# Cross-attention block with a split-precision feed-forward layer on eight cores: the first pair's first layer taken block by block with 128 columns, its first block from slot 39 on, and w1 staged in buffers of its own

## The chip, the cores and the metric

The kernel runs on all eight cores of one Trainium2 chip. Each core has five engines that run side by side: TensorE (PE; its weight loads are shown apart as PEld), VectorE (DVE), ScalarE (ACT), GpSimd (POOL) and SyncE (SP), which here only issues DMAs. The batch of 16 sequences is divided so that each core computes two, with no exchange between cores. The metric is the device time in microseconds (us) of the slowest core; lower is better.

## The reference, cut to what matters

```python
def reference(x, ctx, g_xattn, g_ffn, w1, b1, w2, b2):      # x, ctx: (16, 512, 512) f32
    # 16 heads of 32, window |i - j| <= 128, keys = values = ctx, queries = layernorm(x)
    s = einsum("bhnd,bhmd->bhnm", heads(layernorm(x)), heads(ctx)) / sqrt(32)
    s = s * local_mask + NEG * (1 - local_mask)
    x = x + tanh(g_xattn) * merge(softmax(s) @ heads(ctx))
    h  = relu(layernorm(x) @ w1.T + b1)                      # w1: (2048, 512)
    y  = q(h, 4, 3) @ q(w2, 4, 3).T + q(b2, 5, 10)           # q: rounded to a small float format
    return x + tanh(g_ffn) * q(y, 5, 10)
```

## The kernel before

A core's 1024 rows are 8 blocks of 128 rows (n = 0..7, four to a sequence). Everything is laid out on one clock of **slots** t = -30 .. 185. For each slot every engine has a list of what it issues, and the engines meet only in semaphores. An engine works through its own list in order, so what it waits for holds back everything behind it.

Attention takes one head per slot: block n, head h has its scores in slot 16n + h. In slot t PE computes the scores of head t (`s_bank`, L878), from which DVE takes the row maxima (L649). Eight slots later PE computes the transposed scores (`t_bank`, L839), ACT applies the exponential (L499), and POOL cuts the window's corners with one or two selects per four heads (L442). PV products (L899) and row sums (L912) follow every fourth slot, 16 slots after the scores. From the fourth block on ACT also computes a second exponential per head for the sums (L510), in place of L912. PE waits for ACT's exponential of two slots earlier before it writes a `t_bank`, and for DVE's maximum of two slots earlier before it writes an `s_bank`. In slots up to 39 PE also issues one filler matmul per slot whose result nobody reads (L847).

Keys and queries reach PE as pairs of 16-bit numbers. For block n the split is made by ACT and POOL (`k_split` L427, `q_split` L449), transposed by PE (L753), packed by DVE (`packed_k` L562), and brought to its rows by four DMAs on SP's queue (L368 for keys, L378 for queries). Scores of block 2 (slot 32) are the first to need the keys of block 3, so they wait until those four DMAs have landed.

The feed-forward layers run on pairs of blocks (`ffn`, L780), four pairs of 32 slots each from `FFN_AT` = 54 on. The first layer of a pair takes 24 slots: for each of 16 tiles f of w1 there are 12 matmuls with 256 columns (both blocks of the pair), 8 per slot (L798), and then one ACT activation `hq` (L476) that reads the bank. Two banks alternate, so tile f+2 waits for the activation of tile f. The second layer takes 8 slots (L813). The normalised block n is ready for it (`xt_hi` L522, `xt_lo` L623) in slot 16n + 36.

w1 comes in 16 pieces of 256 KB. SP issues piece f (L389) once the stage that it reuses is free (piece f-4 done by POOL), ACT rounds it to `w_hi` in slot 8 + 4f (L516), and POOL subtracts to get `w_lo` in the two slots behind it (L462). The four stages are parts of `hq` and `y16`, which are not yet in use then. In slots 16 to 19 SP also issues the second sequence's x and ctx, eight DMAs of 256 KB (L382, L383).

Of the kernel before, what the change touches and what calls it, by code (L numbers as in the profile page):

```python
# [19 lines left out]
ACT = mybir.ActivationFunctionType  # L20
F32 = mybir.dt.float32
# [5 lines left out]
P = 128  # L27
# [5 lines left out]
DC = 4  # L33
# [3 lines left out]
HALF = 2  # L37
# [6 lines left out]
W1_STAGES = 4  # L44
# [27 lines left out]

FFN_AT = HEADS * (HALF - 1) + XT_AT + 2
FFN1_RATE, FFN2_RATE = 8, 4

WARM_UP = {K_HI_AT: 7, QT_AT + 1: 3}
FILLED = range(40)
W1_AT, W1_STEP = 8, 4
W2_AT, W2_STEP = FFN_AT - 4, 2
BULK_AT = 16  # L80

# [28 lines left out]
def flamingo_block(nc, x, ctx_in, g_xattn, g_ffn, w1t, b1t, w2t, b2, picks, out):  # L110
# [12 lines left out]
    def due(t, at):  # L123

        return [n for n in range(BLOCKS) if t == HEADS * n + at]

    def ffn1_done_at(s, f):

        return FFN_AT + FFN_SLOTS * s + (3 * DC * (f + 1) - 1) // FFN1_RATE

    def ffn2_done_at(n):

# [24 lines left out]
    with ExitStack() as stack:  # L157
        def sb(name, shape, dt):
            return stack.enter_context(nc.sbuf_tensor(name, shape, dt))
# [19 lines left out]
        packed_q = sb("packed_q", [P, PAIRS, P], F16)  # L179
        w1_hi = sb("w1_hi", [P, DC, F], F16)  # L180
        w1_lo = sb("w1_lo", [P, DC, F], BF16)
        w2_q = sb("w2_q", [P, FT, D], F8)
        xt_hi = sb("xt_hi", [P, DC, 2, HALF, P], F16)
        xt_lo = sb("xt_lo", [P, DC, 2, HALF, P], F16)
# [125 lines left out]


        def w1_stage(f):
            i = f % W1_STAGES
            quarter = FT // 4
            buffer = (hq[:, (i + 1) * quarter:(i + 2) * quarter].rearrange("p f s t -> p (f s t)") if i < 3
                      else y16[:].rearrange("p t d -> p (t d)"))
            return buffer.bitcast(F32).rearrange("p (c o) -> p c o", c=DC)

        def w2_stage(k):
            return y[:, k % 2, :]  # L320
# [146 lines left out]
        def _(act):  # L467
            for t in CLOCK:

                for s in range(HALVES):  # L470
                    for f in range(FT):
                        if t == ffn1_done_at(s, f) + 1:
                            act.wait_ge(ffn1_done, s * FT + f + 1)
                            if s == 0 and f in (FT // 4, FT // 2, 3 * FT // 4):
                                act.wait_ge(w1_lo_done, 2 * (FT - W1_STAGES + 4 * f // FT))
                            nc.scalar.activation(hq[:, f, s % 2, :], f_bank[(f + 1) % 2][:, 0:HALF * P], ACT.Relu,  # L476
                                                 bias=b1_sb[:, f:f + 1], saturate=False).then_inc(hq_done, 1)
                if t == 12:
# [39 lines left out]
                for n in due(t, XT_AT):  # L518
                    act.wait_ge(xT_done, n + 1)
                    if n >= 2 * HALF:  # L520
                        act.wait_ge(ffn1_done, FT * (n // HALF - 1))
                    nc.scalar.activation(xt_of(xt_hi, n), m_bank[:].rearrange("p (c t) -> p c t", c=DC),  # L522
                                         ACT.Copy).then_inc(xt_hi_done, 1)

# [192 lines left out]
        def _(pe):  # L717
# [62 lines left out]
            def ffn(t, part):  # L780

                s, n = divmod(t - FFN_AT, FFN_SLOTS)
                if not 0 <= s < HALVES:
                    return
                if n < FFN1_SLOTS:
                    for k in range(part * FFN1_RATE // 2, (part + 1) * FFN1_RATE // 2):
                        f, i = divmod(n * FFN1_RATE + k, 3 * DC)
                        if i == 0:
                            if f == 0:
                                pe.wait_ge(xt_lo_done, HALF * (s + 1))  # L790
                            if s == 0:
                                pe.wait_ge(w1_lo_done, 2 * (f + 1))
                            if f >= 2:
                                pe.wait_ge(hq_done, s * FT + f - 1)
                            elif s > 0:
                                pe.wait_ge(y16_done, HALF * (s - 1) + f + 1)
                        w, xt = ((w1_hi, xt_hi), (w1_hi, xt_lo), (w1_lo, xt_hi))[i // DC]
                        last = nc.tensor.matmul(f_bank[(f + 1) % 2][:, 0:HALF * P], w[:, i % DC, f * P:(f + 1) * P],  # L798
                                                xt[:, i % DC, s % 2].rearrange("p t c -> p (t c)"),
                                                start=(i == 0), stop=(i == 3 * DC - 1))  # L800
                        if i == 3 * DC - 1:
                            last.then_inc(ffn1_done, 1)
                else:
                    tb, n = divmod(n - FFN1_SLOTS, FFN2_SLOTS)
                    for k in range(part * FFN2_RATE // 2, (part + 1) * FFN2_RATE // 2):
                        f = n * FFN2_RATE + k
                        if f == 0 and tb == 0:
                            pe.wait_ge(hq_done, s * FT + FT - 1)
                        if s == 0 and tb == 0:
                            pe.wait_ge(w2_done, f + 1)  # L810
                        if f == FT - FFN2_RATE and tb == 0:
                            pe.wait_ge(hq_done, (s + 1) * FT)
                        last = nc.tensor.matmul(f_bank[(tb + 1) % 2][:], hq[:, f, s % 2, tb * P:(tb + 1) * P], w2_q[:, f, :],  # L813
                                                start=(f == 0), stop=(f == FT - 1))
                    if f == FT - 1:
# [137 lines left out]
```

## Time and profile before

| | us |
|---|---|
| time, median of 3 runs | 248.5 (246.19 to 249.17) |
| the profiled execution's own time | 247.14 |
| its span (slowest core, core 3) | 245.4 |
| its other cores | 242.4 to 245.2 |

On core 3, the scores of these slots start at: slot 16 at 29.36 us, slot 32 at 46.50, slot 39 at 55.47, slot 44 at 60.52, slot 48 at 66.23, slot 54 at 76.02, slot 64 at 94.12, slot 70 at 104.14, slot 78 at 115.30, and the last one, slot 127, at 187.49. The rest of the span is feed-forward work.

The profiled execution's own time is 1.74 us over its span. A page of the profile gives the busy time per engine, which is an average; the chain of waits, which is followed back from the last instruction, tells which engine set the end in each stretch. In the chain, an engine's rows are as long as the step to the next piece, so they show the spacing of instructions and not their full latency.

### The profile page before, as it was taken

The numbers are of one execution on the slowest core, as the hardware profiler recorded it, in microseconds if no ns is written. First come the engines' busy times: TensorE is split into PE (matmuls) and PEld (weight loads), VectorE is DVE, ScalarE is ACT, GpSimd is POOL, SyncE is SP. The second block draws the span as 40 slices with busy tenths as digits, with TensorE's granted clock in tenths as the row PEclk, the third lists the DMA queues.
The fourth block names the chain that finished last, engine by engine and source line by source line (L and its number), as shares of the span: only waits on it lengthen the run. The fifth ranks groups of instructions, "written<-read, shape, count | busy, mean of one in ns | idle before, by whom it ended". The sixth has DMA issues, their size and how long they took to land.

```text
span 245.4 us, 6670 instructions; the slowest of 8 cores (242.4 to 245.4 us)
## 1 busy us (share of the span) xinstructions
PE 221.7 (90%) x2548; PEld 167.3 (68%) x2548; DVE 148.2 (60%) x458; ACT 153.4 (63%) x421; POOL 88.4 (36%) x140
## 2 busy tenths in 40 slices
PE   6469889987977999799989999999999999999993
PEld 5425546755855888688558888875788886588851
DVE  1688677778667457577988696569756403800022
ACT  3524777588586777877867889888688631033310
POOL 7114749359666844492513122113212110000000
PEclk9756999999997999999999999999999999999999
DMA  6984689713643744137212300000110000110002
GB/s 140 243 195 118 167 199 336 175 45 85 142 135 82 223 126 120 45 100 194 52 45 77 80 22 0 3 0 3 43 47 3 4 0 0 45 43 3 0 0 85
DMA packets 12191, 21.01 MB, mean 86 GB/s; under 512 B 2240, under 2 KB 2240, under 8 KB 12160
## 3 DMA queue, kind: packets, MB, share of 16 engines
q1 hardware_dynamic: 12160, 20.59, 31.3%
q8 instruction: 20, 0.33, 0.6%
q14 instruction: 11, 0.09, 0.1%
HBM read 13.38 MB, written 2.10 MB: 63 GB/s over the span
## 4 chain that ended last, share of the span: by engine, by line
PE 73%; ACT 8%; DVE 7%; DMA 4%; issue 3%; POOL 3%; SPq 1%; ACTq 0%; DVEq 0%
PE f_bank L798 34%; PE f_bank L813 10%; PE o_bank L899 7%; PE t_bank L839 7%; PE s_bank L878 5%; PE m_bank L777 3%; DMA ctx_sb<-in_ctx 2%; ACT probs_t L499 2%; PE m_bank L753 2%; PE t_bank L912 2%; DVE stats L689 2%; DVE masked L649 1%; ACT queries L503 1%; ACT xt_hi L522 1%; DMA keys<-packed_k 1%
## 5 line engine op out<-in xcount | busy, mean ns | idle before, releaser
L649 DVE CUSTOM_DVE_ANT_0 masked<-s_bank,mask 128x256 f32<-128x256 f32 (+1 forms) x128 | 61.6, 488 | 27.5 <-PE s_bank L878 25.5
L499 ACT ACTIVATE probs_t<-t_bank 128x256 f32<-128x256 f32 (+1 forms) x128 | 54.7, 434 | 3.1 <-PE t_bank L839 2.6
L476 ACT ACTIVATE hq<-f_bank,b_sb 128x256 fp8e4<-128x256 f32 x64 | 30.3, 474 | 40.3 <-PE f_bank L798 40.2
L442 POOL TENSOR_SCALAR_AFFINE_SELECT probs_t<-probs_t 128x512 f32<-128x512 f32 x48 | 30.4, 650 | 60.8 <-ACT probs_t L499 60.7
L510 ACT ACTIVATE masked<-masked,nbias 128x256 f32<-128x256 f32 (+1 forms) x80 | 44.2, 553 | 1.1 <-DVE nbias L649 1.1
L839 PE MATMUL t_bank<-queries,keys 128*128 128x128 f16 x320 | 39.4, 221 | 5.3 <-ACT queries L503 4.3
L878 PE MATMUL s_bank<-keys,queries 96*128 96x256 f16 (+1 forms) x128 | 39.9, 312 | 3.5 <-DVE nmax L649 1.7
L798 PE MATMUL f_bank<-xt_hi,w_lo 128*128 128x256 f16 x256 | 39.0, 275 | 0.0
L798 PE MATMUL f_bank<-xt_hi,w_hi 128*128 128x256 f16 x256 | 38.9, 275 | 0.1
L798 PE MATMUL f_bank<-xt_lo,w_hi 128*128 128x256 f16 x256 | 38.9, 275 | 0.0
L839 PEld LDWEIGHTS t_bank<-queries,keys 128*128 128x128 f16 x320 | 24.3, 98 | 21.1 <-ACT probs_t L499 10.7
L813 PE MATMUL f_bank<-w_q,hq 128*128 128x512 fp8e4 x128 | 31.5, 378 | 0.0
L798 PEld LDWEIGHTS f_bank<-xt_hi,w_hi 128*128 128x128 f16 x256 | 25.0, 98 | 3.9 <-DVE xt_lo L623 0.6
L798 PEld LDWEIGHTS f_bank<-xt_hi,w_lo 128*128 128x128 bf16 x256 | 25.1, 99 | 3.6 <-issue 0.2
L798 PEld LDWEIGHTS f_bank<-xt_lo,w_hi 128*128 128x128 f16 x256 | 25.0, 98 | 3.5 <-issue 0.2
L899 PE MATMUL o_bank<-probs_t,ctx_sb 128*32 128x128 f32 x640 | 24.1, 277 | 0.0
L619 DVE TENSOR_TENSOR y<-f_bank,b_q 128x512 f16<-128x512 f32 x8 | 5.5, 690 | 25.5 <-PE f_bank L813 25.5
L899 PEld LDWEIGHTS o_bank<-probs_t,ctx_sb 128*32 128x32 f32 x640 | 15.5, 109 | 6.6 <-issue 4.2
L813 PEld LDWEIGHTS f_bank<-w_q,hq 128*128 128x128 fp8e4 x128 | 12.5, 98 | 10.3
L878 PEld LDWEIGHTS s_bank<-keys,queries 96*128 96x128 f16 x128 | 13.1, 102 | 7.6 <-DVE nmax L649 4.9
L847 PE MATMUL f_bank<-ident 128*128 128x512 f16 x40 | 17.4, 434 | 0.0
L462 POOL TENSOR_TENSOR w_lo<-hq,w_hi 128x256 bf16<-128x256 f32 x24 | 16.2, 686 | 0.0
(85 smaller groups left out, 285.5 us busy)
## 6 DMA issues: line engine op xcount, KB each, us to landing
y<-in_L_ffn_w SPq DMA_DIRECT2D x20, 256.0 KB, 3.5
hq<-in_L_ffn_w SPq DMA_DIRECT2D x12, 256.0 KB, 3.9
ctx_sb<-in_ctx SPq DMA_DIRECT2D x8, 256.0 KB, 7.0
x<-in_x SPq DMA_DIRECT2D x8, 256.0 KB, 7.0
out_y<-y SPq DMA_DIRECT2D x8, 256.0 KB, 2.0
queries<-packed_q SPq DMA_DIRECT2D x14, 128.0 KB, 2.6
keys<-packed_k SPq DMA_DIRECT2D x12, 128.0 KB, 2.9
queries<-packed_q SPq DMA_DIRECT2D x14, 64.0 KB, 2.1
```

The lines of the kernel that those rows point to most:

```text
L442: nc.gpsimd.affine_select(out=corner, in_=corner, compare_op=ALU.is_ge, fill=0.0, base=0, pattern=[[0, GRP], [-1 if before else 1, P]], ch ...
L462: nc.gpsimd.tensor_tensor(w1_lo[w1_tile(f)][:, rows], w1_stage(f)[:, rows], w1_hi[w1_tile(f)][:, rows], ALU.subtract).then_inc(w1_lo_done, 1)
L476: nc.scalar.activation(hq[:, f, s % 2, :], f_bank[(f + 1) % 2][:, 0:HALF * P], ACT.Relu, bias=b1_sb[:, f:f + 1], saturate=False).then_inc( ...
L499: nc.scalar.activation(probs_t[:, u % PROBS, h % GRP, 0:width * P], tile[:, 0:width * P], ACT.Exp, scale=SCALE).then_inc(expt_done, 1)
L510: nc.scalar.activation(scaled, scaled, ACT.Exp, bias=nbias[:, m:m + 1], scale=-1.0, accum_out=sums[:, n, h:h + 1]).then_inc(exp_done, 1)
L649: nc.vector.tensor_tensor_reduce(masked[:, m % 3, 0:width * P], tile[:, 0:width * P], mask[:, col:col + width * P], scale, BIG, ALU.add, A ...
L798: last = nc.tensor.matmul(f_bank[(f + 1) % 2][:, 0:HALF * P], w[:, i % DC, f * P:(f + 1) * P], xt[:, i % DC, s % 2].rearrange("p t c -> p ...
L813: last = nc.tensor.matmul(f_bank[(tb + 1) % 2][:], hq[:, f, s % 2, tb * P:(tb + 1) * P], w2_q[:, f, :], start=(f == 0), stop=(f == FT - 1))
L839: last = nc.tensor.matmul(tile[:, j * P:(j + 1) * P], keys[:, lo + j, place(h), :], queries[:, n % QUERIES, place(h), :], start=True, stop ...
L847: nc.tensor.matmul(f_bank[1][:], ident16[:], ident16[:].unsqueeze(1).broadcast_to([P, 4, P]), start=True, stop=True)
L878: nc.tensor.matmul(tile[:, 0:width * P], queries[0:ROWS, n % QUERIES, place(h), :], keys[0:ROWS, lo:lo + width, place(h), :], start=True, ...
L899: last = nc.tensor.matmul(o_bank[h4 * DH:(h4 + 1) * DH, g * P:(g + 1) * P], ctx_sb[n // BLK][:, lo + j, at:at + DH], probs_t[:, u % PROBS, ...
```

## The change

- The first layer of the first pair (blocks 0 and 1) is done block by block. There are 2 x 16 steps of 12 matmuls with 128 columns in place of 16 steps of 12 with 256 columns, and 32 activations `hq` of 128 columns in place of 16 of 256.
- In slots 39 to 53 PE issues 6 of these matmuls per slot (90, all of block 0). In slots 54 to 77 it issues the other 294, 12 or 13 per slot, where 8 with 256 columns stood. The other three pairs are as before.
- The filler matmul of slot 39 is gone, since its bank is now in use.
- w1 has four stages of its own (`w1_raw`), and a piece is taken every three slots (`W1_STEP` = 3): the last `w_hi` is in slot 53 and not 68. ACT's three waits for the old stages are gone.

```diff
-FILLED = range(40)
-W1_AT, W1_STEP = 8, 4
+EARLY_AT, EARLY_RATE = XT_AT + 3, 6
+FILLED = range(39)
+W1_AT, W1_STEP = 8, 3
...
+    EARLY = EARLY_RATE * (FFN_AT - EARLY_AT)
+    SINGLE = HALF * FT * 3 * DC
+    def single_upto(t):
+        if t <= EARLY_AT:
+            return 0
+        if t <= FFN_AT:
+            return EARLY_RATE * (t - EARLY_AT)
+        return min(SINGLE, EARLY + (SINGLE - EARLY) * (t - FFN_AT) // FFN1_SLOTS)
...
+                for i in range(HALF * FT):
+                    if t == single_done_at(i) + 1:
+                        tb, f = divmod(i, FT)
+                        act.wait_ge(ffn1_done, i + 1)
+                        nc.scalar.activation(hq[:, f, 0, tb * P:(tb + 1) * P], f_bank[(i + 1) % 2][:, 0:P], ACT.Relu,
+                                             bias=b1_sb[:, f:f + 1], saturate=False).then_inc(hq_done, 1)
-                            if s == 0 and f in (FT // 4, FT // 2, 3 * FT // 4):
-                                act.wait_ge(w1_lo_done, 2 * (FT - W1_STAGES + 4 * f // FT))
...
+                if t < FFN_AT + FFN1_SLOTS:
+                    first, last_one = single_upto(t), single_upto(t + 1)
+                    middle = (first + last_one) // 2
+                    for o in range(*((first, middle), (middle, last_one))[part]):
+                        step, i = divmod(o, 3 * DC)
+                        tb, f = divmod(step, FT)
+                        if i == 0:
+                            if f == 0:
+                                pe.wait_ge(xt_lo_done, tb + 1)
+                            if tb == 0:
+                                pe.wait_ge(w1_lo_done, 2 * (f + 1))
+                            if step >= 2:
+                                pe.wait_ge(hq_done, step - 1)
+                        w, xt = ((w1_hi, xt_hi), (w1_hi, xt_lo), (w1_lo, xt_hi))[i // DC]
+                        last = nc.tensor.matmul(f_bank[(step + 1) % 2][:, 0:P], w[:, i % DC, f * P:(f + 1) * P],
+                                                xt[:, i % DC, 0, tb, :], start=(i == 0), stop=(i == 3 * DC - 1))
+                        if i == 3 * DC - 1:
+                            last.then_inc(ffn1_done, 1)
+                    return
```

The order of instructions shows where this moves work. On SP's queue, ahead of the four DMAs that bring the keys of block 3 (`keys<-packed_k`), this stands before the change, from the last pair but one of the bulk loads of x and ctx on (L389 are pieces of w1):

```order
L389 DMA hq<-in_L0_ffn_w1 128x512 [waits w1_lo_done]
L382 DMA x1_1<-in_x 128x512
L383 DMA ctx_sb1<-in_ctx_1024 128x512
L389 DMA y16<-in_L0_ffn_w1 128x512 [waits w1_lo_done]
L368 DMA keys<-packed_k 64x1024 [waits k_packed]
L368 DMA keys<-packed_k 32x1024
```

And this stands there now (L406 are the pieces of w1, L385 the keys):

```order
L399 DMA x1_1<-in_x 128x512
L400 DMA ctx_sb1<-in_ctx_1024 128x512
L406 DMA w1_raw<-in_L0_ffn_w1 128x512 [waits w1_lo_done] x3
L385 DMA keys<-packed_k 64x1024 [waits k_packed]
L385 DMA keys<-packed_k 32x1024
```

Pieces 8 and 9 of w1 now stand ahead of the keys of block 3. Piece 8 stood behind them before, and piece 9 further behind. Each waits for a `w_lo` of POOL.

On POOL, from the step `rstd1` of block 4 (slot 36) to the split of its queries (slot 42), this stands before:

```order
L435 TENSOR_TENSOR rstd1<-veps1,mhalf 128x1 [waits veps1_done]
L442 AFFINE_SELECT probs_t<-probs_t 128x4x128 [waits expt_done]
L442 AFFINE_SELECT probs_t<-probs_t 128x4x128
L462 TENSOR_TENSOR w1_lo<-y16,w1_hi 128x2x128 [waits w1_hi_done] x2
L442 AFFINE_SELECT probs_t<-probs_t 128x4x128 [waits expt_done]
L442 AFFINE_SELECT probs_t<-probs_t 128x4x128
L462 TENSOR_TENSOR w1_lo<-hq,w1_hi 128x2x128 [waits w1_hi_done]
L449 TENSOR_TENSOR q_split<-norm1,q_split 128x16x32 [waits q_hi_done]
```

And now:

```order
L452 TENSOR_TENSOR rstd1<-veps1,mhalf 128x1 [waits veps1_done]
L459 AFFINE_SELECT probs_t<-probs_t 128x4x128 [waits expt_done]
L459 AFFINE_SELECT probs_t<-probs_t 128x4x128
L479 TENSOR_TENSOR w1_lo<-w1_raw,w1_hi 128x2x128 [waits w1_hi_done] x3
L459 AFFINE_SELECT probs_t<-probs_t 128x4x128 [waits expt_done]
L459 AFFINE_SELECT probs_t<-probs_t 128x4x128
L479 TENSOR_TENSOR w1_lo<-w1_raw,w1_hi 128x2x128 [waits w1_hi_done]
L466 TENSOR_TENSOR q_split<-norm1,q_split 128x16x32 [waits q_hi_done]
```

Four subtractions of w1 stand between the two, where three stood.

On PE, slots 54 and 55 had this before (from the first matmul of the first layer on):

```order
L798 MATMUL f_bank<-xt_hi,w_hi 128x256 [waits w1_lo_done,xt_lo_done]
L798 MATMUL f_bank<-xt_hi,w_hi 128x256 x3
L798 MATMUL f_bank<-xt_lo,w_hi 128x256 x4
L839 MATMUL t_bank<-queries,keys 128x128 [waits sums_copied,expt_done]
L839 MATMUL t_bank<-queries,keys 128x128 x2
L878 MATMUL s_bank<-keys,queries 128x256 [waits max_done]
L798 MATMUL f_bank<-xt_hi,w_lo 128x256 x4
L798 MATMUL f_bank<-xt_hi,w_hi 128x256 [waits w1_lo_done]
L798 MATMUL f_bank<-xt_hi,w_hi 128x256 x3
```

And now, in the same slots:

```order
L818 MATMUL f_bank<-xt_lo,w_hi 128x128 x2
L818 MATMUL f_bank<-xt_hi,w_lo 128x128 x4
L818 MATMUL f_bank<-xt_hi,w_hi 128x128 [waits hq_done,w1_lo_done]
L818 MATMUL f_bank<-xt_hi,w_hi 128x128 x3
L818 MATMUL f_bank<-xt_lo,w_hi 128x128 x2
L877 MATMUL t_bank<-queries,keys 128x128 [waits sums_copied,expt_done]
L877 MATMUL t_bank<-queries,keys 128x128 x2
L916 MATMUL s_bank<-keys,queries 128x256 [waits max_done]
```

Between two scores there are now 12 matmuls of 128 columns where there were 8 of 256. A wait for ACT's `hq` comes with every 12th matmul, as in the other pairs, which is now about once per slot.

## Rows read from the trace of the kernel before

**Rows 1.** The page: span, and the granted clock in 40 slices of the span.
```profile
span 245.4 us, 6670 instructions; the slowest of 8 cores (242.4 to 245.4 us)
PEclk9756999999997999999999999999999999999999
```

**Rows 2.** Spans and mean granted clock of the cores.
```profile
core 0: 245.2 us, clock 0.976
...
core 7: 243.6 us, clock 0.968
```

**Rows 3.** Chain of waits in slots 54 to 61: start, length of the step, what.
```profile
76.29 0.88 PE f_bank L798 x8
...
86.42 0.11 PE t_bank L839 x2
86.53 0.11 PE s_bank L878
...
87.52 0.45 PE m_bank L753 x8
```

**Rows 4.** Busy time by stretch: PE, PEld, DVE, ACT, POOL, clock, DMA share, GB/s.
```profile
32.00:46.00 14.00, 12.56 (x184) 8.68 (x184) 10.39 (x34) 10.87 (x27) 9.38 (x14) 1.00 0.98 270
...
55.50:61.30 5.80, 4.53 (x79) 3.16 (x80) 4.65 (x15) 4.79 (x12) 5.80 (x10) 1.00 0.33 89
61.30:68.30 7.00, 6.74 (x140) 5.69 (x141) 5.01 (x15) 3.45 (x8) 4.12 (x7) 1.00 0.65 147
68.30:76.00 7.70, 4.09 (x74) 2.79 (x72) 5.22 (x19) 7.49 (x22) 3.88 (x6) 1.00 0.48 145
76.00:97.00 21.00, 21.00 (x277) 17.98 (x277) 12.46 (x44) 14.14 (x45) 13.34 (x22) 0.92 0.51 140
97.00:104.00 7.00, 5.77 (x68) 4.63 (x65) 4.16 (x17) 6.52 (x21) 3.54 (x6) 1.00 0.13 40
```

**Rows 5.** Chain of waits ahead of the transposes of slot 44.
```profile
58.21 1.17 POOL probs_t L442 x2
59.38 0.63 POOL w_lo L462
60.02 1.13 POOL q_split L449
...
61.28 0.61 PE m_bank L753 x8
```

**Rows 6.** PE in time order, start of slot 32: core 0, then core 7.
```profile
46.30 0.32 PE L878 MATMUL s_bank<-keys,queries 96*128 96x384 f16 x1 [0.70 <-DMA keys<-packed_k]
...
46.36 0.32 PE L878 MATMUL s_bank<-keys,queries 96*128 96x384 f16 x1 [0.62 <-DMA keys<-packed_k]
```

**Rows 7.** SP's queue on core 3 in time order; landing of the keys' DMAs.
```profile
38.66 2.34 SPq L368 DMA_DIRECT2D keys<-packed_k  x4
...
DMA to landing us min/median/max: 4.5/4.5/5.8
```

**Rows 8.** ACT in 76 to 97 us by form: count, busy, mean ns, idle before.
```profile
L499 ACT ACTIVATE probs_t<-t_bank 128x256 f32<-128x256 f32 x9 | 3.4, 379 | 0.0
L476 ACT ACTIVATE hq<-f_bank,b_sb 128x256 fp8e4<-128x256 f32 x7 | 3.3, 474 | 4.8 <-PE f_bank L798 4.8
L516 ACT ACTIVATE w_hi<-hq 128x512 f16<-128x512 f32 x3 | 1.9, 627 | 0.0
...
L490 ACT ACTIVATE sums_t<-t_bank 128x128 f32<-128x128 f32 x2 | 0.5, 274 | 0.9 <-PE t_bank L839 0.9
```

**Rows 9.** Chain of waits in 97 to 104 us, ACT's spacing.
```profile
97.83 0.49 ACT masked L510 x2
...
99.60 0.36 ACT hq L476
99.96 0.27 ACT probs_t L499
```

**Rows 10.** The page, part 5: a group of weight loads, count, busy, mean ns, idle before.
```profile
L839 PEld LDWEIGHTS t_bank<-queries,keys 128*128 128x128 f16 x320 | 24.3, 98 | 21.1 <-ACT probs_t L499 10.7
```

## Prediction: what the change does to the time

> **What bounds the kernel now.** I read the cores' spans first, then the chain of waits, then the busy time by stretch, and for the DMAs the order in time of SP's queue. The reader is to see in each who sets the time in which stretch.
>
> The slowest cores are 3 and 0 at 245.4 and 245.2 us; core 7 follows at 243.6 [rows 1, 2]. The profiled execution took 247.14 us, 1.74 more than its span. The median of the runs shown is 248.5, so the profiled execution lies 1.4 us under it and inside their range.
>
> In the feed-forward stretch from slot 54 on, the chain is PE alone up to 97 us: PE is busy for 21.0 of 21.0 us [rows 4]. A slot's eight matmuls with 256 columns take 0.88 us there, 110 ns each [rows 3]. The mean granted clock of 76 to 97 us is 0.92 [rows 4]: some 3.4 of the 21 us (0.08 / 0.5) ran at the lower level, 1.2 GHz. PE was busy all the time, so core 3 lost half of that, about 1.65 us. What went before was a quiet PE: busy for 4.09 of 7.70 us from 68.3 on, while ACT was busy for 7.49 [rows 4]. Core 7's span is shorter by 1.8, and I take it, from its span alone, as a core that the low clock did not hit in this stretch.
>
> Ahead of slot 54 the engines take turns. From 55.5 to 61.3 us POOL is busy without a gap, 5.80 of 5.80 us [rows 4], and its `q_split` releases PE's transposes in slot 44 [rows 5]. From 61.3 to 68.3 PE has 6.74 of 7.00. From 68.3 to 76.0 it is ACT. Ahead of slot 32 it is a DMA: on cores 0 and 7 PE stands idle for 0.70 and 0.62 us until the keys of block 3 have landed [rows 6]. On core 3 PE gets there at the same moment. The DMA engines are 98% busy from 32 to 46 us, at 270 GB/s [rows 4], with the second sequence's bulk loads.
>
> **The matmuls.** Eight transposes of 128 columns, each with its own weights, take 0.45 us: 56 ns each [rows 3]. I take 56 for the new matmul. It has the same shape (128 rows, 128 columns, 16 bit, a weight load for each). In slots 54 to 77 PE then issues 294 x 56 = 16.5 us of first layer, where 192 x 110 = 21.1 stood: 4.6 us less, 0.19 per slot. In slots 39 to 53 it issues 90 x 56 = 5.0 us more, 0.34 per slot. In all, PE's work stays nearly the same. It is only moved into a stretch that has room.
>
> The Trainium skill speaks against this. "TensorE: Matmul & The Clock Gate", section "Back-to-back issue gap", gives about 81 ns per matmul of 128 columns for a sustained stream of weight loads and matmuls, and 56 only for the matmul by itself. By 81 ns slots 54 to 77 would hold 23.8 us of first layer and not 16.5, an estimate, and the change would lose. The row of eight transposes, which is such a stream, shows 56.
>
> **What of the 4.6 us is kept.** A plain slot on PE is 0.11 + 0.11 + 0.88 = 1.10 us now [rows 3] and 0.91 then. ACT's plain slot is an exponential at 0.27, a second one with its sum at 0.49, and `hq` [rows 9]. The `hq` of 256 columns is spaced 0.36. Between 128 and 256 columns ACT's activations differ by 379 - 274 = 105 ns [rows 8], so I take 0.26 for 128 columns. One stands in each slot now, two in three slots before. That makes 1.02 us for ACT against 1.00 before: in plain slots ACT is slower than the new PE slot, and it catches up in the slots with PV products. Over 76 to 104 us (slots 54 to 69) ACT is busy for 14.14 + 6.52 = 20.7 of 28 us [rows 4]. It loses the last four `w_hi` (4 x 0.63 = 2.5, [rows 8]) and gains 16 x 0.37 - 10.7 x 0.47 = 0.9. That is 19.1 us of the 23.3 that would be left (28 less 16 x 0.19 and 1.65), or 82%. So most of the gain holds, not all. From 97 to 104 us ACT sets the pace already (6.52 of 7.00), and there only the missing `w_hi` helps. Bounds: 4.6 if ACT never holds PE up; 0.08 x 24 = 1.9 if every slot runs at ACT's 1.02. I take **-3.6**, nearer the upper end because of the 82%.
>
> **The clock.** In slots 39 to 53 the new work is 0.34 us per slot. The filler of slots up to 39 is one matmul of 512 columns, about 0.22 us at the spacing above, and under it no slice between 25 and 68 us shows a lower clock [rows 1]. So I expect the low stretch in slots 54 to 56 to go on the cores that have it: **-1.65** on cores 0 and 3, and 0 on core 7. Bounds 0 and -1.65.
>
> **The keys of block 3.** Pieces 8 and 9 of w1 now stand on SP's queue ahead of the four DMAs of these keys. Piece 9 waits for POOL's second `w_lo` of piece 5. In the trace the keys are issued from 38.66 to 40.5 us, and the last lands 5.8 us after its issue [rows 7]. POOL's list up to that `w_lo`, counted from 36.6 us: two `w_lo` (1.3), a select (0.6, half of a pair's 1.17), two `w_lo` (1.3) [rows 5]. It ends at 39.8, and with the issue of piece 9 (0.6, a quarter of the keys' 2.34) the keys start at 40.4, 1.8 late. Counted by bytes, two pieces are 512 KB ahead of them, and at 270 GB/s [rows 4] that is 1.9 us as well. These two are the same delay seen twice, not a sum. The slots behind slot 32 all follow in order, as PE's list does. Bounds: 0 if the queue has drained by then, 3.5 if both add up and nothing overlaps. I take **+1.9**.
>
> **POOL ahead of slot 44.** Four `w_lo` now stand between the `rstd` of block 4 and its `q_split`, three before. POOL has no gap there [rows 4], and one takes 0.63 us [rows 5]. PE waits for it, with the PV products of slot 44 and everything else behind. **+0.6**. If POOL has a head start, 0.
>
> **PE from slot 44 to 48.** In this stretch PE has no room: 6.74 of 7.00 us. Slots 45 to 48 are added with 4 x 0.34 = 1.35. Some of it falls into a wait for the exponential: **+1.1**, bounds 0.3 and 1.7. Slots 39 to 44 lie beside POOL, where PE is busy for 4.53 of 5.80, much of it latency, so 5 x 0.34 is covered; without that cover it would be 1.7. **ACT from 68.3 to 76 us** gets about two more `hq` in its chain, 2 x 0.26: **+0.5**, bounds 0 and 1.2 (with one more `w_hi`). Its `w_hi` are as many as before there. Nothing is added to DVE. The stages of w1 themselves cost nothing, and neither do the three waits that go: they name pieces that were done by then.
>
> **Sum.** Core 3: -3.6 - 1.65 + 1.9 + 0.6 + 1.1 + 0.5 = -1.15, so a span of 244.2. Core 7 has no clock term: +0.5, so 244.1. The slowest core ends at about 244.2, and the execution takes 244.2 + 1.74 = 246.0, 1.1 less than its own 247.14. Set against the median of 248.5 the same step gives 247.4. I say **246.8**, between the two.
>
> **Rivals.**
> *A, the losses ahead of slot 54 are mostly hidden.* For it: DVE and POOL run ahead while PE waits for the keys, so the delays overlap and don't add up. Against it: POOL's busy stretch without a gap. Then only 1 us is lost, and 4.4 is kept: core 3 at -5.0 (240.4), core 7 at -3.4 (240.2). Time 242.1, and 243.5 on the median's scale, at the edge of 2%.
> *B, slower: the keys of block 3 come later than I think.* If the two delays add up, slot 32 starts 3.5 us late and not 1.9. For it: the queue is 98% busy, and SP holds everything behind piece 9's wait. The others' terms stand, so the sum is +0.45: 247.6, or 248.9. It decides from a delay of 3.05 us on.
> *C, ACT holds PE up in each slot.* Each step waits for the `hq` of two steps back, and there are twice as many steps. Only 1.9 of the 3.6 is then kept, the sum is +0.55, and the time 247.7, or 249.1. Against it: the 82%.
> *D, the stream of 128 columns runs at more than 56 ns.* A weight load takes 98 ns [rows 10] and must hide behind a matmul half as long as before. Half hidden, at 77 ns, PE needs 294 x 21 = 6.2 us more in slots 54 to 77 and up to 1.9 more before them: +5 to +7 in all, so 253. It decides from 60 ns on (1.15 / 294 = 4 ns more). Against it: the eight transposes, whose loads are as long.
> *E, the low clock stays or only moves* to where it hits a busy PE. Then cores 0 and 3 keep 1.65, and the time is 247.7.
>
> **How the numbers follow.** The forecast (within 1.5 us of its sum) has 0.48, A 0.22, B 0.12, C 0.10, D 0.03, E 0.05. The time is that of the forecast. The range of 8 in 10 reaches from near A's upper scale to past C's: 243.3 to 250.3. Cases A and B to E lie on both sides; the forecast's own range is 245.3 to 248.3. Faster by over 2% (under 243.5, about what a measurement of this kernel can tell from no change) takes half of A: 0.12. Slower by over 2% (over 253.5) takes D and a tail of B: 0.04. Within: 0.84.
>
> **What would show it.** On core 3, or whichever is slowest: (1) the eight matmuls' chain row at 0.45 for 8 of the new form, 56 ns each; (2) slots 54 to 78 shorter by 3.6 + 1.65 than the 39.3 us of now; (3) granted clock 1.0 from 60 to 240 us on all cores; (4) the keys' last DMA landed at about 48, and slot 32 released by it; (5) slots 32 to 44 longer by 0.6 with POOL's `q_split` as the releaser, and 44 to 54 longer by 1.6. It is wrong if slot 32 starts as before, if PE's rows in slots 54 to 69 show waits for ACT of over 1 us in sum more than I allow, or if the new matmuls are spaced at 70 ns or more.

## The result and the profile after

The changed kernel takes 250.75 us (median of 4 runs, 249.88 to 278.83), the kernel before 247.83 (4 runs, 246.19 to 249.17). The ratio is 1.0101 with a 95% interval of 1.0059 to 1.0143: it is about 1% slower. (In the execution of 278.83 us four cores had a mean granted clock of 0.82 to 0.86; the ratio leaves it out.) I forecast 246.8 us, a little faster, with a range from 243.3 to 250.3. The time lies above the range, and on the other side of no change.

The page and the cores' spans, as in [rows 1] and [rows 2]:

```profile
span 248.8 us, 7066 instructions; the slowest of 8 cores (242.7 to 248.8 us)
PEclk9756999979999799999999999999999999999999
```
```profile
core 0: 245.3 us, clock 0.970
...
core 3: 248.8 us, clock 0.957
...
core 6: 246.7 us, clock 0.972
core 7: 245.9 us, clock 0.976
```

The span grew from 245.4 to 248.8 us. The clock row now has a low slice near 50 us, which was not there before, beside the one near 80.

Since each slot has one score matmul on PE, its start times cut the span into the same pieces in every kernel. This table gives the length of each piece in us, as the difference of two such starts (the last one ends with the span). "Typical" is the median over the eight cores, those with a low clock included.

| slots | 0-16 | 16-32 | 32-39 | 39-44 | 44-48 | 48-54 | 54-64 | 64-70 | 70-78 | 78-127 | 127-end |
|---|---|---|---|---|---|---|---|---|---|---|---|
| before, typical | 15.08 | 17.58 | 8.97 | 5.05 | 5.71 | 9.79 | 16.48 | 10.03 | 11.15 | 72.18 | 57.89 |
| after, typical | 15.20 | 19.52 | 8.97 | 6.70 | 6.04 | 10.69 | 14.71 | 9.20 | 9.64 | 72.20 | 57.88 |
| before, core 3 | 14.96 | 17.14 | 8.97 | 5.05 | 5.71 | 9.78 | 18.11 | 10.02 | 11.16 | 72.19 | 57.90 |
| after, core 3 | 15.18 | 20.48 | 10.32 | 6.70 | 6.04 | 11.05 | 14.72 | 9.20 | 9.64 | 72.18 | 57.90 |

Slots 54 to 78 are shorter by 4.1 us (37.6 to 33.55 without a low clock). Slots 39 to 54 are longer by 2.6 (20.55 to 23.12), and slots 16 to 32 by 1.9. On core 3 the last is 3.3, slots 32 to 39 are 1.35 longer, and its slot 0 starts 1.0 us later (15.4 and 14.4 us). That start is scatter: over the eight cores it lies from 12.5 to 14.4 us before, from 13.1 to 15.4 after, and from 12.3 to 15.7 in the kernels below.

**The gain is there.** The chain of waits of core 0, which now holds the twelve matmuls of a slot where eight stood in [rows 3]:

```profile
82.01 0.67 PE f_bank L818 x12
82.68 0.17 PE t_bank L877 x3
82.84 0.11 PE s_bank L916
```

That is 56 ns each, next to 110 for the larger ones. In slots 54 to 63 the chain of this core is PE's. From 98.5 to 105.3 us, in slots 64 to 69, it is ACT's for the most part, with an `hq` in each slot:

```profile
103.48 0.27 ACT probs_t L520
103.76 0.48 ACT masked L531 x2
104.24 0.26 ACT hq L491
```

**Slot 32 comes late, for two reasons beside each other.** First the chain of core 0 up to it, as [rows 5] but for the earlier stretch:

```profile
36.93 1.45 POOL w_lo L479 x2
38.38 0.59 POOL probs_t L459
38.97 1.28 POOL w_lo L479 x2
40.27 0.33 SPq L406
40.64 0.47 SPq L385
...
42.45 7.07 DMA keys<-packed_k
```

POOL's two pairs of `w_lo` release SP, SP issues piece 9 and then the keys, and the last of the keys' DMAs takes 7.07 us. Before, this core issued them from 37.6 us on, 24.7 us behind the start of its slot 0; now it is from 40.6 us on, 26.2 behind it. PE waits for them, as in [rows 6] (timeline of PE, core 0):

```profile
49.66 0.32 PE L916 MATMUL s_bank<-keys,queries 96*128 96x384 f16 x1 [1.07 <-DMA keys<-packed_k]
```

On each of the eight cores slot 32 starts 0.13 to 0.15 us behind the landing of the last of these DMAs. But PE waited only 1.07 us there, and the slots ahead of it had been late already. ACT's row in time order shows the second reason:

```profile
45.01 0.63 ACT L537 ACTIVATE w_hi<-w_raw 128x512 f16<-128x512 f32 x1 [2.26 <-DMA w_raw<-in_L_ffn_w]
```

ACT stood idle for 2.26 us in slot 29 until piece 7 of w1 had landed behind the bulk loads. The exponential of slot 29 is queued behind that `w_hi`, and PE needs it for slot 31. Before, piece 7 was due in slot 36.

On core 3, the slowest, both are larger. The last DMA of the keys takes 7.42 us, where [rows 7] had 5.8. ACT waits 3.27 us for piece 7, and PE's long wait comes from there, in slot 31; for the keys themselves PE then waits only 0.22 us. The chain's row, then ACT and PE in time order:

```profile
43.51 7.42 DMA keys<-packed_k
```
```profile
46.92 0.63 ACT L537 ACTIVATE w_hi<-w_raw 128x512 f16<-128x512 f32 x1 [3.27 <-DMA w_raw<-in_L_ffn_w]
```
```profile
48.15 0.34 PE L877 MATMUL t_bank<-queries,keys 128*128 128x128 f16 x3 [1.93 <-ACT probs_t L520]
```

A smaller part of slots 16 to 32 is neither. Slots 16 to 29 take 14.19 us before and 14.71 after, on every core, ahead of both waits.

**Slots 39 to 44 are longer by 1.65 us.** The chain of core 0:

```profile
58.97 0.34 PE f_bank L818 x6
...
59.88 0.34 PE f_bank L818 x6
...
62.55 0.34 PE f_bank L818 x6
...
63.27 0.35 PE f_bank L818 x6
63.65 0.37 ACT hq L491
...
65.64 0.34 PE f_bank L818 x6
65.98 0.45 PE m_bank L774 x8
```

The chain runs through the early matmuls. POOL's `q_split`, which stood in it before [rows 5], no longer does.

**The low clock moved.** Before, the clock fell on seven of eight cores between 70 and 78 us. On cores 0, 2 and 3 that was in slot 54, and slots 54 to 64 took 18.1 us and not 16.5. On four others it was in slot 52, and cost nothing that the pieces show. Now it falls on four cores from 75 to 81 us on, all in slot 52, where slots 48 to 54 take 11.0 us and not 10.4. And it falls on cores 3 and 6 at 50 us, around the start of slot 32 (51.1 us on core 3). Core 3 by stretch, columns as in [rows 4]:

```profile
46.00:50.00 4.00, 2.07 (x20) 1.79 (x19) 1.07 (x5) 3.03 (x7) 1.62 (x3) 1.00 1.03 226
50.00:54.00 4.00, 3.78 (x58) 2.54 (x56) 3.40 (x10) 0.62 (x2) 0.90 (x2) 0.57 0.42 110
```

PE is busy for half of the first stretch, which holds the 1.93 us of its wait, and in the next one the mean granted clock is 0.57. Slots 32 to 39 take 10.3 us on these two cores and 8.97 on the other six.

### The profile page after: what moved, and what is told of

Same layout as the page of the kernel before. It is cut to its first block, busy times and chain, and to the rows that moved or that the text cites. A ratio compares the mean times of both kernels' runs of the same rounds, so it can differ in the third digit from the quotient of the medians.

```text
span 248.8 us, 7066 instructions; the slowest of 8 cores (242.7 to 248.8 us)
## 1 busy us (share of the span) xinstructions
PE 223.2 (90%) x2739; PEld 171.6 (69%) x2739; DVE 150.6 (61%) x458; ACT 156.3 (63%) x437; POOL 88.5 (36%) x140
## 4 chain that ended last, share of the span: by engine, by line
PE 72%; DMA 7%; DVE 7%; ACT 6%; issue 3%; POOL 2%; SPq 2%; DVEq 0%; ACTq 0%
PE f_bank L836 25%; PE f_bank L851 10%; PE o_bank L937 8%; PE f_bank L818 7%; PE t_bank L877 6%; PE s_bank L916 5%; DMA keys<-packed_k 4%; PE m_bank L798 3%; DMA ctx_sb<-in_ctx 3%; PE t_bank L950 2%; PE m_bank L774 2%; SPq L385 2%; DVE masked L670 1%; ACT probs_t L520 1%; DVE stats L710 1%
## 5 line engine op out<-in xcount | busy, mean ns | idle before, releaser
L497 ACT ACTIVATE hq<-f_bank,b_sb 128x256 fp8e4<-128x256 f32 x48 | 22.7, 474 | 30.8 <-PE f_bank L836 30.7
L836 PE MATMUL f_bank<-xt_hi,w_hi 128*128 128x256 f16 x192 | 28.8, 272 | 0.1
L836 PE MATMUL f_bank<-xt_hi,w_lo 128*128 128x256 f16 x192 | 28.8, 272 | 0.0
L836 PE MATMUL f_bank<-xt_lo,w_hi 128*128 128x256 f16 x192 | 28.8, 272 | 0.0
L937 PE MATMUL o_bank<-probs_t,ctx_sb 128*32 128x128 f32 x640 | 25.4, 288 | 0.0
L479 POOL TENSOR_TENSOR w_lo<-w_raw,w_hi 128x256 bf16<-128x256 f32 x32 | 21.5, 687 | 2.5 <-ACT w_hi L537 2.5
L937 PEld LDWEIGHTS o_bank<-probs_t,ctx_sb 128*32 128x32 f32 x640 | 16.3, 113 | 6.5 <-issue 3.4
L836 PEld LDWEIGHTS f_bank<-xt_hi,w_hi 128*128 128x128 f16 x192 | 18.6, 98 | 3.1 <-DVE xt_lo L644 0.6
L836 PEld LDWEIGHTS f_bank<-xt_lo,w_hi 128*128 128x128 f16 x192 | 18.6, 98 | 2.6 <-issue 0.2
L836 PEld LDWEIGHTS f_bank<-xt_hi,w_lo 128*128 128x128 bf16 x192 | 18.5, 98 | 2.6 <-issue 0.2
L851 PEld LDWEIGHTS f_bank<-w_q,hq 128*128 128x128 fp8e4 x128 | 12.5, 98 | 10.3
```

The costliest lines, as they stand in the source:

```text
L479: nc.gpsimd.tensor_tensor(w1_lo[w1_tile(f)][:, rows], w1_stage(f)[:, rows], w1_hi[w1_tile(f)][:, rows], ALU.subtract).then_inc(w1_lo_done, 1)
L937: last = nc.tensor.matmul(o_bank[h4 * DH:(h4 + 1) * DH, g * P:(g + 1) * P], ctx_sb[n // BLK][:, lo + j, at:at + DH], probs_t[:, u % PROBS, ...
```

## The experiments

All pieces are in us, typical core, without a low clock where the kernel has cores of both kinds. "Ratio" is to the kernel before, which ran beside each group (e1 to e4, e5 to e8, e9 to e11, e12) with a median of 247.2 to 247.5 us. Kernels of different groups are better compared by their ratios than by their medians.

| kernel | median | ratio (95%) | 16-32 | 39-44 | 44-48 | 48-54 | 54-78 | 78-127 |
|---|---|---|---|---|---|---|---|---|
| before | 247.83 | | 17.58 | 5.05 | 5.71 | 9.79 | 37.6 | 72.18 |
| changed | 250.75 | 1.0101 (1.0059 to 1.0143) | 19.52 | 6.70 | 6.04 | 10.38 | 33.55 | 72.20 |
| e1_w1_only | 250.77 | 1.0108 (1.0014 to 1.0201) | 19.92 | 5.49 | 5.90 | 9.79 | 37.1 | 72.18 |
| e2_no_early | 252.02 | 1.0160 (1.0120 to 1.0200) | 19.79 | 5.48 | 5.90 | 9.79 | 38.0 | 72.39 |
| e3_keys_first | 249.02 | 1.0045 (1.0009 to 1.0082) | 19.56 | 6.69 | 6.04 | 10.38 | 33.55 | 72.48 |
| e4_bulk_later | 245.68 | 0.9898 (0.9831 to 0.9965) | 17.66 | 6.69 | 6.04 | 10.38 | 33.55 | 72.48 |
| e5_before_bulk_later | 247.23 | 0.9987 (0.9962 to 1.0011) | 17.14 | 5.04 | 5.71 | 9.79 | 37.6 | 72.18 |
| e6_w2_sooner | 245.93 | 0.9924 (0.9901 to 0.9947) | 17.66 | 6.69 | 6.04 | 10.38 | 33.55 | 72.18 |
| e7_rate8 | 247.58 | 1.0014 (0.9994 to 1.0034) | 17.66 | 6.74 | 6.48 | 11.04 | 32.1 | 72.65 |
| e8_early_at_45 | 246.75 | 0.9977 (0.9959 to 0.9995) | 17.66 | 5.92 | 6.05 | 10.38 | 35.6 | 72.35 |
| e9_w1_paced | 246.34 | 0.9972 (0.9942 to 1.0001) | 17.14 | 6.45 | 6.04 | 10.38 | 35.55 | 72.18 |
| e10_fillers | 247.26 | 0.9995 (0.9970 to 1.0021) | 17.14 | 6.45 | 6.26 | 10.38 | 35.6 | 72.18 |
| e11_w1_paced_alone | 247.53 | 1.0010 (0.9974 to 1.0046) | 17.33 | 6.45 | 6.04 | 10.38 | 35.55 | 72.29 |
| e12_w1_between | 246.11 | 0.9945 (0.9912 to 0.9977) | 17.15 | 6.69 | 6.04 | 10.9 | 34.7 | 72.19 |

### Each half of the change alone

The first kernel has only w1's staging of the change, the second all but the early matmuls.

```diff
# e1, against the kernel before
-W1_AT, W1_STEP = 8, 4
+W1_AT, W1_STEP = 8, 3
...
+        w1_raw = sb("w1_raw", [P, W1_STAGES, DC * P], F32)
...
+            return w1_raw[:, f % W1_STAGES].rearrange("p (c o) -> p c o", c=DC)
...
# e2, against the changed kernel
-EARLY_AT, EARLY_RATE = XT_AT + 3, 6
+EARLY_AT, EARLY_RATE = XT_AT + 3, 0
```

> The kernel before, with only the staging of w1 changed (own stages, a piece every three slots); the first layer stays at 256 columns from slot 54 on. Theory: the pace of w1 alone delays the keys of block 3, so slots 16 to 32 last about 2 us more than the 17.1 to 18.0 of before, and the time rises by about 2 us, less up to 0.5 for the four w_hi that leave slots 56 to 68. Slots 39 to 44 stay at 5.05 us if the early matmuls made them longer, and reach 5.7 if POOL's fourth w_lo did. Rival: SP's queue is not the cause, slot 32 starts as before, and the time is unchanged.

> The changed kernel with no matmul of the first layer ahead of slot 54 (16 of 128 columns per slot in slots 54 to 77). Theory: the early matmuls cost what they take from PE in slots 39 to 54, so 39 to 44 falls from 6.7 to 5.05 us, 44 to 48 from 6.05 to 5.7, and 48 to 54 to 9.8. Slots 54 to 78 return to the 37.6 us of before without a low clock, as 16 x 56 ns is 8 x 110. Against the kernel before, the time is about 2 us longer (the keys). Rival C (ACT holds PE up, one hq per 12 matmuls and 1.3 per slot): slots 54 to 78 take over 39 us. Rival D: the matmuls are spaced at more than 56 ns.

The pace of w1 by itself costs as much as the whole change, 1.0108, though with a wide interval (1.0014 to 1.0201). Slots 16 to 32 take 19.9 us. It also gives the share of POOL in slots 39 to 44: 0.44 of the 1.65 us. The chain of core 1 in e1 shows the fourth `w_lo`, where [rows 5] had one of three:

```profile
58.73 2.08 POOL w_lo L459 x3
60.81 1.18 POOL probs_t L439 x2
61.98 0.64 POOL w_lo L459
62.62 1.12 POOL q_split L446
63.74 0.14 issue
63.88 0.61 PE m_bank L748 x8
```

Without the early matmuls (e2) slots 39 to 54 are as in e1, so the rest of their growth, 1.2 + 0.1 + 0.6 = 1.9 us, comes with the early matmuls and their `hq`. Slots 54 to 78 take 38.0 us and not the 37.6 that I expected: 384 matmuls at 56 ns are 0.4 us more than 192 at 110. So ACT adds nothing there. But a plain slot is 0.22 + 0.90 = 1.12 us on PE in e2 and 0.89 in the changed kernel, so e2 does not test ACT at the pace of the latter. What rules rival C out is the 4.1 us that the changed kernel kept, where C left 1.9. The early part is what pays: it adds 1.9 us ahead of slot 54 and takes 4.5 off behind it.

### What holds slot 32: the keys' place in the queue, or the bytes

```diff
# e3, against the changed kernel: pieces 8 and 9 behind the keys of block 3
-                    if t == W1_AT + W1_STEP * (f - W1_STAGES) + 2:
+                    if t == W1_AT + W1_STEP * (f - W1_STAGES) + 2 + {8: 4, 9: 2}.get(f, 0):
# e4, against the changed kernel: three pairs of bulk loads in slots 27, 31 and 35, not 17 to 19
-                    if t == BULK_AT + n - BLK:
+                    if t == (BULK_AT, 27, 31, 35)[n - BLK]:
```

> The changed kernel with pieces 8 and 9 of w1 issued behind the DMAs of the keys of block 3, where they stood ahead of them. Nothing else differs. Theory: slot 32 is held back by these two pieces on SP's queue, so slots 16 to 32 fall by about 2 us on every core, back to 17.1 to 18.0, and the time by about 2 us against the changed kernel, to about 1 us over or under the kernel before. Rival: the DMA engines are full whatever the order, and slot 32 gains under 0.7 us.

> The changed kernel with three of the four pairs of bulk loads of the second sequence (x and ctx) moved from slots 17 to 19 to slots 27, 31 and 35. Pieces 8 and 9 of w1 still stand ahead of the keys of block 3, and SP still waits for POOL ahead of them. If bytes on the queue hold the keys back, 1.5 MB less stand ahead of them and slot 32 comes at least 2 us sooner than in the changed kernel, likely 3, under the kernel before. If SP's wait for w_lo of piece 5 does it, the keys are issued as late as now (39 to 41 us), and slot 32 gains only the shorter landing (5.8 to about 3 us).

In e3 the keys of block 3 landed nearly as early as before the change (at 45.2 to 46.9 us on the eight cores; before, 44.3 to 46.3), and slot 32 still came 1.6 to 3.8 us after that, with the same 19.6 us for slots 16 to 32. My expectation failed. ACT's row in time order, core 0 of e3, shows what was left:

```profile
44.53 0.63 ACT L537 ACTIVATE w_hi<-w_raw 128x512 f16<-128x512 f32 x1 [2.81 <-DMA w_raw<-in_L_ffn_w]
```

Piece 7 of w1 alone holds slot 32 back as long as both did. (The time is a little better, 1.0045 against 1.0101, with intervals that overlap.) The two waits lie beside each other, and taking one away uncovers the other. In e4 both go: slots 16 to 32 take 17.66 us on each of the eight cores, and the kernel is about 1% faster than before (0.9898, with an interval of 0.9831 to 0.9965). SP's wait for POOL was the same: core 0 issued the keys from 38.6 us on, 25.8 behind the start of its slot 0. But the DMAs were faster. The landing of the keys' DMAs in core 0 of the changed kernel, and then in e4:

```profile
DMA to landing us min/median/max: 6.4/6.5/7.1
```
```profile
DMA to landing us min/median/max: 2.4/2.8/3.0
```

So it is the bytes in the queue, the bulk loads beside the pieces of w1, that make both late. The 0.5 us that are left against the 17.14 of e5 below are the growth of slots 16 to 29. They go with w1's pace (17.14 again in e9): more `w_hi` fall on ACT there.

### Is it the bulk loads' own gain, and what is an early matmul worth?

```diff
# e5: the kernel before, with the bulk loads as in e4
# e6, against e4
-W2_AT, W2_STEP = FFN_AT - 4, 2
+W2_AT, W2_STEP = FFN_AT - 8, 2
# e7, against e4
-EARLY_AT, EARLY_RATE = XT_AT + 3, 6
+EARLY_AT, EARLY_RATE = XT_AT + 3, 8
# e8, against e4
-EARLY_AT, EARLY_RATE = XT_AT + 3, 6
-FILLED = range(39)
+EARLY_AT, EARLY_RATE = XT_AT + 9, 6
+FILLED = range(45)
```

> The kernel before with only the bulk loads moved to slots 27, 31 and 35. It tells how much of the gain of e4_bulk_later is the bulk loads' own. Theory: before the change slot 32 waited for the keys' landing on most cores, by up to 0.9 us. So slots 16 to 32 fall to 17.1 us on all cores (from 17.1 to 18.0), and the time by 0.3 to 0.9 us. The rest of e4's gain, slots 39 to 78 at 56.7 in place of 58.2 us, stays away. Rival: the bulk loads held the kernel before back by 1.5 us or more, and then the layer's change is worth nothing.

> e4_bulk_later with the staging of w2 four slots sooner (from slot 46 on). In the changed kernel slots 78 to 127 last 72.2 to 73.0 us where they lasted 72.18 on all cores before. Theory: slots 54 to 78 became 4 us shorter, so the last pieces of w2, which pass two stages one after the other, come after PE wants them; sooner by four slots, all cores show 72.18 again, and the time falls by 0.2 to 0.7. POOL's casts in slots 46 and 48 may cost up to 0.6 in slots 44 to 54. Rival: the extra time has another cause and stays.

> e4_bulk_later with 8 and not 6 matmuls per slot in slots 39 to 53: 120 in all, 30 more. It gives the price of an early matmul. From the runs so far: 90 early ones add 1.2 us to slots 39 to 44 and 0.7 to 44 to 54, 21 ns each on average. Theory: 30 more cost 0.6 to 1.2 us there, as slots 39 to 44 have no room left, and save 30 x 56 ns = 1.7 us in slots 54 to 78, unless ACT is the limit there by now, in which case they save under 0.8 and the time rises.

> e4_bulk_later with the early part from slot 45 on and not 39, at the same 6 per slot (54 early matmuls and not 90), and the filler kept up to slot 44. Theory: slots 39 to 44 go back to the 5.49 us of e1_w1_only (from 6.69), since PE itself, and not POOL, made them longer. Slots 54 to 78 get 36 matmuls back, 2.0 us. The time is about 0.8 us longer than e4's. Rival (my forecast): the early matmuls of slots 39 to 43 are covered by POOL, and slots 39 to 44 stay at 6.7.

The later bulk loads give the kernel before almost nothing: 0.9987, with no change inside the interval. Slots 16 to 32 took 17.14 us on all its cores, as expected, but that time was not seen in the median. So the gain of e4 belongs to the layer's change, once the queue is out of its way.

How much of that gain is work, and how much is the clock? Without a low clock, the pieces of e4 are only some 0.7 us shorter than those of e5 (+0.5, +1.65, +0.3, +0.6, -4.1 and +0.3). But in the profiled executions five of e5's cores, its slowest among them, lose 1.65 us more to a low clock in slots 54 to 56, and none of e4's does. In e6 it falls on four cores, in slots 51 to 53, for 0.65 to 1.0 us. So part of the gain is that a fall of the clock costs less in the new order. Its share of the time is open, as the other executions have only a mean clock.

In e6 slots 78 to 127 are back at 72.18 us on all cores. PE's wait in the changed kernel, in the waits of core 7 from 115 to 125 us, was this one:

```profile
POOL w_q L472 <- DMA y<-in_L_ffn_w: 4.9, 2, 3.4
PEld f_bank L851 <- POOL w_q L472: 1.1, 1, 1.1
```

The shorter slots ahead of it had made the last pieces of w2 late. That cost up to 0.8 us, on core 7. The time itself did not fall measurably against e4 (0.9924 and 0.9898, with intervals that overlap).

e7 puts a price on 30 more early matmuls: 1.1 us in slots 39 to 54 and 1.4 off behind them. What is won is lost again where the clock falls, on five cores of this run: 0.9 us in slots 48 to 54 and 1.5 behind them (14.72 + 9.78 in place of 14.04 + 9.0). The ratio is 1.0014, where e4 has 0.9898 and e6 0.9924.

e8 moves the start behind slot 44. Slots 39 to 44 fall from 6.69 to 5.92 us, so it was the early matmuls that made them long, with the two `hq` that they bring (one of 0.37 us stands in the chain above). They don't reach the 5.49 of e1, and what differs is the filler, which I had let run on through slots 40 to 44: 5 x 0.22 us of PE's work whose result nobody reads goes with 0.43 us there. The early matmuls in these slots cost 1.2 us for 30, or 40 ns each of the 56 that they save later. The kernel as a whole, at 0.9977, is slower than e4 and e6.

### A gentler pace for w1, and the clock

```diff
# e9, against e6; e11 is the same edit in the changed kernel itself
-W1_AT, W1_STEP = 8, 3
+W1_SLOT = (8, 12, 16, 20, 24, 28, 32, 36, 40, 43, 46, 49, 52, 54, 56, 58)
...
# e12, against e6
-W1_AT, W1_STEP = 8, 3
+W1_SLOT = (8, 12, 16, 20, 24, 28, 32, 35, 38, 41, 44, 47, 50, 52, 54, 56)
...
# e10, against e9, ahead of the scores of slots 48 to 53
+                    for _ in range(2 if 48 <= t < 54 else 0):
+                        nc.tensor.matmul(tile[:, 0:2 * P], ident16[:], ident16[:].unsqueeze(1).broadcast_to([P, 2, P]),
+                                         start=True, stop=True)
```

> The changed kernel with w1 taken every four slots up to slot 40 and then every three, later every two (last w_hi in slot 58); the bulk loads stay where they were before. Pieces 7, 8 and 9 are then issued where they stood before the change. Theory: it is these pieces on SP's queue beside the bulk loads that hold slot 32, so slots 16 to 32 return to 17.1 to 18.0 us (from 18.5 to 20.5), and the time falls by about 2 us against the changed kernel, to 1 us under the kernel before. Slots 39 to 44 keep the 1.2 us of PE. Rival: the layer's change itself holds slot 32, which then stays at over 18.5.

> The same slots for w1 together with the later bulk loads and the sooner w2 of e6_w2_sooner. The version meant to beat both kernels. Theory: slots 16 to 32 last 17.14 us on all cores (17.66 in e6, with one more w_hi on ACT), slots 39 to 44 lose up to 0.4 of 6.69, slots 48 to 54 are as long or 0.3 longer. Sum: 0.5 to 1.0 us under e6, 2.5 to 3 us under the kernel before. Rival: PE has to wait for the late pieces in slots 59 to 62, and slots 54 to 64 last longer than 14.7 by more than was won.

> e9_w1_paced with two filler matmuls of 256 columns (0.22 us in all) in each of the slots 48 to 53, ahead of the scores. It tests my step on the clock. In all runs with the early matmuls about half of the cores still fall to the lower clock near 75 us, where slots 48 to 54 last 11.0 in place of 10.4 us. Theory: the stretch is quiet because PE waits for ACT, and 0.22 us more of matmuls per slot keeps the clock on more cores, with slots 48 to 54 at 10.4 to 10.9 us on all. Rival: the clock falls on as many cores as before, and the fillers only add up to 1.3 us.

> e9_w1_paced with the last pieces of w1 two slots sooner (last w_hi in slot 56; pieces 7 to 15 in slots 35, 38, 41, 44, 47, 50, 52, 54, 56), the later bulk loads and the sooner w2 kept. Theory: PE's wait for w_lo in slots 59 to 61, which made slots 54 to 64 last 16.7 us in e9, comes from POOL, which is busy without a gap from slot 52 on; with the pieces two slots sooner it is 14.7 to 15.3. Slots 16 to 32 stay at 17.14, slots 39 to 44 are at 6.7. The time is 0.3 to 0.6 us under e6's, 2 us under the kernel before. Rival: POOL's work only moves, and slots 54 to 64 stay over 16.

In e11 the bulk loads are where they were, and slots 16 to 32 are back at 17.1 to 17.75 us. This is a third way to the same cause: pieces 7 to 9 of w1 beside the bulk loads. The time is that of the kernel before, 1.0010. But slots 54 to 64 take 16.7 us and not 14.7. The chain of core 0 in e9 shows the reason that the rival had named:

```profile
84.89 1.26 POOL w_lo L479 x2
86.16 1.12 POOL q_split L466
87.28 0.55 POOL w_q L472
87.83 0.64 POOL w_lo L479
88.47 0.05 issue
88.51 0.56 PE f_bank L818 x7
```

PE waits for the last `w_lo`. Two slots sooner (e12), it is still 15.8 us there. Neither is the gain that I had expected: 0.9972 and 0.9945 are not under e6's 0.9924. So the pace of three slots was right for the end of w1. It was only wrong beside the bulk loads. The version to keep is e4, or e6 with the steadier end: 0.9898 and 0.9924 of the kernel before, with intervals that overlap.

The fillers of e10 say nothing on the clock, as e9 itself had no fall between 70 and 80 us on any core. They added 0.2 us to slots 44 to 48, and the ratio is 0.9995 where e9 has 0.9972, with intervals that overlap.

## Why the prediction was wrong, step by step

- **The matmuls at 56 ns: right.** The chain shows 0.67 us for twelve, so rival D falls. The rule of the Trainium skill, "TensorE: Matmul & The Clock Gate", section "Back-to-back issue gap", of some 81 ns in a sustained stream of 128 columns does not hold for this trace.
- **What of the 4.6 us is kept, -3.6: right, somewhat small.** It was -4.1. `hq` with 128 columns took 370 ns and was spaced at 0.26 us, as forecast. ACT held PE up in part, where I had put it: of the 0.5 us that is missing, 0.3 is in slots 64 to 70, which became 0.83 us shorter where 6 x 0.19 = 1.1 was to be had.
- **The keys of block 3, +1.9: the size was right on the typical core, the list of loads behind it was not complete.** Slots 16 to 32 grew from 17.58 to 19.52 us, 0.5 of it from ACT's `w_hi` in slots 16 to 29, which I had left out. The keys were issued 1.5 us later behind the start of slot 0 on core 0 and 1.9 later on core 3 (26.1 in place of 24.3); the forecast was 1.8. What failed is the list of what stands beside the bulk loads: I looked at pieces 8 and 9 on SP's queue, and not at when ACT wants piece 7. It is due in slot 29 and no longer in slot 36, and it made ACT wait for 2.26 us on core 0. This wait does not add to that for the keys, as both end at slot 32: e3 took the keys' away and won nothing in these slots.
- **"The same delay seen twice, not a sum": this failed on core 3.** There slots 16 to 32 grew by 3.3 us. The keys were issued 1.9 us later, and their last DMA took 1.6 us more (7.42 in place of 5.8). These are rival B's amount and its reason. On the other seven cores the last landing took between 1.1 us less and 0.5 more.
- **The clock, -1.65: this step failed, and in two ways.** First, I had put 0.34 us of matmuls per slot in the place of a cure. The fall near 75 us did not go. It came on four cores and not seven, but e3, with the same early matmuls, has seven, and e1, e2 and e5 without them have four, five and five, so no run shows that they keep it away. What changed is its price: 0.65 us in slots 48 to 54, where on cores 0, 2 and 3 it had cost 1.65 in slots 54 to 64 and on four others nothing. Second, PE was quiet ahead of slot 32, and cores 3 and 6 fell to the lower clock at 50 us, for 1.35 and 1.4 us. I had given rival E 5% and had not asked what my own term, a late slot 32, would do to the clock. On core 3 the two together are +1.35 + 0.65 - 1.65 = +0.35 where I had -1.65. In e1, e2 and e3, where slot 32 is as late, five, one and four of eight cores fell around slot 32; in the 80 cores of the ten kernels in which it is not late, the one before among them, none did. That the quiet PE brings the fall is the reading that fits; which of the cores fall, it does not say.
- **POOL ahead of slot 44, +0.6, and "slots 39 to 44 lie beside POOL, so 5 x 0.34 is covered": the second half failed.** POOL's share was 0.44 (e1). The share of the early matmuls, with their `hq`, was 1.2 where I had 0. The cover that [rows 5] show is PE's wait in slot 44, which is under 0.8 us (score at 60.52, transposes at 61.28). In the four slots ahead of it PE is idle between waits that follow each other in order, and 30 matmuls put there moved what follows by 40 ns each.
- **PE from slot 44 to 48, +1.1: too large**, 0.33. **ACT from slot 48 to 54, +0.5: right**, 0.6, with an `hq` spaced at 0.26 us in the chain there; no run separates it from the matmuls.
- **Not forecast:** the last pieces of w2, up to 0.8 us (e6), and the later start of slot 0 on core 3, which is bad luck of this execution.

On core 3 the sum comes out as 1.0 (later start) + 0.2 + 3.3 + 1.35 + 1.65 + 0.3 + 1.3 - 5.7 = 3.4, from 245.4 to 248.8 us. Slots 48 to 54 (1.3) hold the 0.65 of the clock, and slots 54 to 78 (-5.7) the 1.65 of the fall that is no longer there. Against the forecast of -1.15 that is 4.6 us too many. The clock makes 2.0 of them, slots 16 to 32 1.4, slots 39 to 44 1.05, the start and slots 0 to 16 1.2; the other terms give 1.1 back. Without the clock and the start, the typical core has +1.9 + 1.65 + 0.3 + 0.6 - 4.1 = +0.4. The change nearly paid for itself there, and e4 shows that it does once slot 32 is not late.

## What to carry to other kernels

When a change takes work earlier, list every load that comes due earlier with it, and lay that list beside the times at which the DMA queue is full. Each engine that such a load can hold up needs its own look, as two waits of equal length beside each other show only as one. A stretch that the trace calls idle on PE need not be room: here work of 56 ns put into it cost 40. And a fall of the clock is priced by what stands where it hits, so ask of each new wait whether the clock can fall behind it.

## What the runs showed of the hardware

- The same four DMAs of keys took 6.4 to 7.1 us to land with the bulk loads ahead of them, and 2.4 to 3.0 us without (e4), on the same core.
- A late slot 32 has a second price. On cores 3 and 6 of the changed kernel the clock fell to its lower level at 50 us (0.57 on the mean from 50 to 54 us on core 3, after a stretch with PE busy for 2.07 of 4.00 us), and the seven slots there took 1.35 and 1.4 us more. On the other six cores, with the same list, it did not.
- The same fall near 75 us cost nothing on four cores of the kernel before (slot 52), 1.65 us on three (slots 54 to 56), and 0.65 us on four of the changed kernel (slot 52).
- Near 75 us the fall is not settled. It came on 7 cores of 8 before, and without early matmuls on 4 in e1, 5 in e2 and 5 in e5. With early matmuls in the slots ahead of it, it came on 4 in the changed kernel, 7 in e3, 0 in e4, 4 in e6, 5 in e7, 3 in e8, 0 in e9, e10 and e11 (one of e9's fell at 88 us), and 4 in e12. e7, with the most of them, had five, so more work there does not keep it away. What decides it, I leave open.
